# Norms in two halves on three engines, a layer 0 copy and square moved to ScalarE, and half of a layer 1 sum moved to TensorE

## What was changed

A norm works on two halves of four tiles. The statistics of both halves stay on VectorE; the reciprocal is taken for each half, and a `shift` of minus mean times reciprocal is computed for ScalarE. ScalarE normalises tiles 0, 1, 4 and 5, VectorE 2, 6 and 7, GpSimd 3. TensorE takes the tiles in the order 0, 2, 1, 3, 6, 4, 7, 5.

In layer 0's heads, ScalarE copies the transposed sums from PSUM to `token_raw`, from which VectorE divides one step later than before, and ScalarE makes the middle third of the fourth powers, VectorE the outer two.

At the end of a layer 1 feed-forward, ScalarE makes diagonal matrices of the weights of tiles 0 to 3, TensorE runs seven filler matmuls and then multiplies the loaded rows of these tiles by the diagonals, adding the two in PSUM. VectorE sums tiles 4 to 7 as before and adds TensorE's result from PSUM, two tiles at a time.

```diff
--- before.py
+++ after.py
@@ -125,43 +125,87 @@
         mean_var_done = st.sem("mean_var_done")
         sd_done = st.sem("sd_done")
         rstd_done = st.sem("rstd_done")
-        xn_ready = st.sem("xn_ready")
+        shift = st.sb("shift", [P, TILES])
+        shift_done = st.sem("shift_done")
+        by_act = st.sem("by_act")
+        by_pool = st.sem("by_pool")
+        by_dve = st.sem("by_dve")
         turned = st.sem("turned")
         per_half = TILES // HALVES
         over, Stage.over = Stage.over, []
         block = st.block()
 
-        if over:
-            @block.gpsimd
-            def _(pool):
+        @block.gpsimd
+        def _(pool):
+            if over:
                 nc.clear_and_free_semaphores(over)
+            pool.wait_ge(shift_done, 1)
+            pool.tensor_scalar(xn[:, 3, 0:D], core.x[:, 3, :], mean_var[:, 3, 0:1], rstd[:, 3:4],
+                               ALU.subtract, ALU.mult).then_inc(by_pool, 1)
 
         if prefetch is not None:
             @block.sync
             def _(sp):
                 prefetch(sp)
 
+        def half_of(h):
+            return slice(h * per_half, (h + 1) * per_half)
+
         @block.vector
         def _(dve):
-            for t in range(TILES):
-                dve.bn_stats(stats[:, t, :], core.x[:, t, :]).then_inc(stats_done, 1)
-            for t in range(TILES):
-                dve.wait_ge(stats_done, t + 1)
-                dve.bn_aggr(mean_var[:, t, :], stats[:, t, :]).then_inc(mean_var_done, 1)
-            dve.wait_ge(sd_done, 1)
-            dve.reciprocal(rstd[:], sd[:]).then_inc(rstd_done, 1)
-            dve.wait_ge(rstd_done, 1)
-            for t in range(TILES):
+            def stats_of(h):
+                for t in range(h * per_half, (h + 1) * per_half):
+                    dve.bn_stats(stats[:, t, :], core.x[:, t, :]).then_inc(stats_done, 1)
+
+            def mean_var_of(h):
+                for t in range(h * per_half, (h + 1) * per_half):
+                    dve.wait_ge(stats_done, t + 1)
+                    dve.bn_aggr(mean_var[:, t, :], stats[:, t, :]).then_inc(mean_var_done, 1)
+
+            def scales_of(h):
+                at = half_of(h)
+                dve.wait_ge(sd_done, h + 1)
+                dve.reciprocal(rstd[:, at], sd[:, at]).then_inc(rstd_done, 1)
+                dve.wait_ge(rstd_done, h + 1)
+                dve.wait_ge(mean_var_done, (h + 1) * per_half)
+                dve.scalar_tensor_tensor(out=shift[:, at], in0=mean_var[:, at, 0], scalar=-1.0, in1=rstd[:, at],
+                                         op0=ALU.mult, op1=ALU.mult).then_inc(shift_done, 1)
+
+            def normalise(t):
                 dve.tensor_scalar(xn[:, t, 0:D], core.x[:, t, :], mean_var[:, t, 0:1], rstd[:, t:t + 1],
-                                  ALU.subtract, ALU.mult).then_inc(xn_ready, 1)
+                                  ALU.subtract, ALU.mult).then_inc(by_dve, 1)
+
+            stats_of(0)
+            mean_var_of(0)
+            stats_of(1)
+            mean_var_of(1)
+            scales_of(0)
+            normalise(2)
+            scales_of(1)
+            normalise(6)
+            normalise(7)
             for h in range(HALVES):
                 dve.wait_ge(turned, KC * per_half * (h + 1))
                 dve.tensor_copy(core.xnT[:, 1, h * HALF:(h + 1) * HALF], turn[:, 1, h, :])
 
         @block.scalar
         def _(act):
-            act.wait_ge(mean_var_done, TILES)
-            act.activation(sd[:], mean_var[:, :, 1], ACT.Sqrt, bias=core.norm_eps[:]).then_inc(sd_done, 1)
+            def deviation_of(h):
+                at = half_of(h)
+                act.wait_ge(mean_var_done, per_half * (h + 1))
+                act.activation(sd[:, at], mean_var[:, at, 1], ACT.Sqrt, bias=core.norm_eps[:]).then_inc(sd_done, 1)
+
+            def normalise(t):
+                act.wait_ge(shift_done, t // per_half + 1)
+                act.activation(xn[:, t, 0:D], core.x[:, t, :], ACT.Identity, bias=shift[:, t:t + 1],
+                               scale=rstd[:, t:t + 1]).then_inc(by_act, 1)
+
+            deviation_of(0)
+            deviation_of(1)
+            normalise(0)
+            normalise(1)
+            normalise(4)
+            normalise(5)
             for h in range(HALVES):
                 act.wait_ge(turned, KC * per_half * (h + 1))
                 act.copy(core.xnT[:, 0, h * HALF:(h + 1) * HALF], turn[:, 0, h, :])
@@ -172,8 +216,9 @@
             for i in range(WARM):
                 pe.matmul(turn[:, i % KC, (i // KC) % HALVES, :], core.ident[:], core.zeros[:, 0:HALF],
                           start=True, stop=True)
-            for t in range(TILES):
-                pe.wait_ge(xn_ready, t + 1)
+            for t, made, count in ((0, by_act, 1), (2, by_dve, 1), (1, by_act, 2), (3, by_pool, 1),
+                                   (6, by_dve, 2), (4, by_act, 3), (7, by_dve, 3), (5, by_act, 4)):
+                pe.wait_ge(made, count)
                 for c in range(KC):
                     pe.transpose(turn[:, c, t // per_half, (t % per_half) * P:(t % per_half + 1) * P],
                                  xn[:, t, c * P:(c + 1) * P], core.ident[:]).then_inc(turned, 1)
@@ -1055,6 +1100,7 @@
             NF = 6
             fourth = [st.sb(f"fourth{i}", [P, 2, 3 * P]) for i in range(NF)]
             raw = [st.sb(f"raw{i}", [P, SEQ]) for i in range(2)]
+            token_raw = [st.sb(f"token_raw{i}", [P, 2 * P]) for i in range(2)]
             inverse = [st.sb(f"inverse{i}", [P, 2, ROWS]) for i in range(2)]
             ps_s = [st.ps(f"ps_s{i}", [P, 2, HALF]) for i in range(NP)]
...
@@ -1132,7 +1181,7 @@
                 def turn(m):
                     pe.wait_ge(raw_ready, m + 1)
                     if m >= 1:
-                        pe.wait_ge(o_ready, m)
+                        pe.wait_ge(token_raw_ready, m)
                     for t in range(2):
                         tr = pe.transpose(ps_n[:, t * P:(t + 1) * P], raw[m % 2][:, t * P:(t + 1) * P], core.ident[:])
                     tr.then_inc(turned, 1)
@@ -1160,7 +1209,7 @@
 
                 pe.wait_ge(ones_ready, 2)
                 pe.wait_ge(held.out_loaded, 16)
-                for m in range(QUADS + 5):
+                for m in range(QUADS + 6):
                     if m < QUADS:
                         scores(2 * m)
...
@@ -1185,6 +1234,7 @@
                     act.wait_ge(scored, n + 1)
                     if n >= NB:
                         act.wait_ge(fourth_ready, n - NB + 1)
+                        act.wait_ge(middle_ready, n - NB + 1)
                     act.activation(squares[n % NB][:].rearrange("p i k n -> p i (k n)"),
                                    ps_s[n % NP][:, :, 0:3 * P], ACT.Square).then_inc(squared, 1)
 
@@ -1193,21 +1243,38 @@
                     act.copy(oT[:, :, b * SEQ:(b + 1) * SEQ], ps_turn[b % 2].rearrange("p (c n) -> p c n", c=KC))\
                         .then_inc(oT_ready, 1)
 
-                for m in range(QUADS + 5):
+                def take_tokens(m):
+                    act.wait_ge(turned, m + 1)
+                    if m >= 2:
+                        act.wait_ge(o_ready, m - 1)
+                    act.copy(token_raw[m % 2][:], ps_n[:, 0:2 * P]).then_inc(token_raw_ready, 1)
+
+                def middle(n):
+                    act.wait_ge(squared, n + 1)
+                    if n >= NF:
+                        act.wait_ge(summed, (n - NF) // 2 + 1)
+                    act.activation(fourth[n % NF][:, :, P:2 * P], squares[n % NB][:, :, 1, :], ACT.Square)\
+                        .then_inc(middle_ready, 1)
+
+                for m in range(QUADS + 6):
                     if 3 <= m < QUADS + 3:
                         take(m - 3)
+                    if 4 <= m < QUADS + 4:
+                        take_tokens(m - 4)
                     if m < QUADS:
                         square(2 * m)
+                        middle(2 * m)
                         square(2 * m + 1)
-                    if m > QUADS:
-                        take_turned(m - QUADS - 1)
+                        middle(2 * m + 1)
+                    if m > QUADS + 1:
+                        take_turned(m - QUADS - 2)
 
             @block.vector
             def _(dve):
                 def normalise(m):
                     group, b, _ = place(2 * m)
-                    dve.wait_ge(turned, m + 1)
-                    sums = ps_n[:, 0:2 * P].rearrange("p (t j d) -> p t j d", t=2, j=ROWS)
+                    dve.wait_ge(token_raw_ready, m + 1)
+                    sums = token_raw[m % 2][:].rearrange("p (t j d) -> p t j d", t=2, j=ROWS)
                     dve.reciprocal(inverse[m % 2][:], sums[:, :, :, HEAD]).then_inc(inverse_ready, 1)
...
@@ -1226,9 +1293,9 @@
                     dve.wait_ge(masked, n + 1)
                     if n >= NF:
                         dve.wait_ge(summed, (n - NF) // 2 + 1)
-                    sq = squares[n % NB][:].rearrange("p i k n -> p (i k n)")
```

(68 more changed lines are left out.)

## The program it belongs to

```python
def norm(x):                       # before every sublayer, eleven times in all
    return (x - mean(x)) / sqrt(var(x) + 1e-5)

def layer0_attention(q, k, v):     # 16 heads of width 16, per sequence, causal
    a = tril((q @ k.T) ** 4)
    return (a / a.sum(-1)) @ v

def layer1_ffn(x):                 # x + 0.5 * (...), twice
    # 8 experts, each token takes 2 of them, plus one shared expert
    return shared(x) + sum(weight[k] * expert[k](x) for k in range(2))
```

## Baseline

| what | value |
|---|---|
| time, median of 3 runs | 1899.73 us (1899.71 to 1903.91) |
| time of the profiled execution | 1905.51 us |
| its span | 1903.8 us |
| granted TensorE clock, mean | 0.939 |
| TensorE matmul busy | 1661.2 us (87%) |
| VectorE busy | 1219.2 us (64%) |
| ScalarE busy | 830.4 us (44%) |
| GpSimd busy | 559.7 us (29%) |

### Profiler output for the unedited kernel

The page is one execution under the profiler, slowest core; times in us unless marked ns, Lnnn a source line. Parts: engine busy times, 40 slices in busy tenths (PEclk is TensorE's granted clock), DMA queues, the critical chain, the costliest instruction groups (busy, mean ns, idle before and its releaser), DMA issues. The chain is left out here.

```text
span 1903.8 us, 39497 instructions
## 1 busy us (share of the span) xinstructions
PE 1661.2 (87%) x15045; PEld 1102.9 (58%) x15045; DVE 1219.2 (64%) x3344; ACT 830.4 (44%) x1860; POOL 559.7 (29%) x731
## 2 busy tenths in 40 slices
PE   4896799995999996777899999999999897769989
PEld 1454455563557564455476676676676774555556
DVE  7868833344664345846799999998998337743461
ACT  5523512221772222232777777777777202321120
POOL 5532700331551331571321221222221003740000
PEclk9897899996999997888999999999999897989999
DMA  8000002512500614774101101101100316951000
GB/s 331 1 1 1 2 1 73 153 42 92 221 2 19 202 36 148 243 256 176 47 24 36 36 24 36 36 25 36 35 25 25 86 42 210 324 197 40 1 3 22
DMA packets 54126, 157.52 MB, mean 83 GB/s; under 512 B 12565, under 2 KB 27065, under 8 KB 49670
## 3 DMA queue, kind: packets, MB, share of 16 engines
q1 hardware_dynamic: 44054, 129.81, 20.3%
q0 software_dynamic: 9888, 25.20, 4.0%
HBM read 116.34 MB, written 40.48 MB: 82 GB/s over the span
## 5 line engine op out<-in xcount | busy, mean ns | idle before, releaser
L2876 DVE SCALAR_TENSOR_TENSOR l_heads_taps<-l_heads_padded,l2a_conv,l_heads_taps 128x1024 f32<-128x1024 f32 x144 | 184.6, 1291 | 9.2 <-ACT l_heads_taps L2715 7.4
L2479 PE MATMUL l_heads_bank<-xnT,l2a_w 128*128 128x512 f32 x256 | 129.1, 619 | 0.0
L2479 PE MATMUL l_heads_ps_p<-xnT,l2a_w 128*128 128x512 f32 x256 | 127.6, 613 | 0.0
L173 PE MATMUL norm_turn<-zeros,ident 128*128 128x512 f32 x110 | 55.1, 652 | 41.3 <-PEq L67 41.3
L3101 POOL TENSOR_TENSOR l_heads_e<-l2a_table,l_heads_row 128x512 f32<-128x512 f32 x32 | 34.4, 1076 | 180.4 <-DVE l_heads_first L2886 160.3
L164 ACT ACT_TABLE_LOAD x9 | 11.5, 1283 | 167.9 <-PEq L67 167.9
L3112 POOL TENSOR_SCALAR l_heads_rstd<-l_heads_mean_var 128x8 f32<-128x8 f32 x16 | 3.9, 244 | 261.2 <-DVE l_heads_mean_var L2953 261.2
L2017 POOL TENSOR_TENSOR l_heads_e<-l_heads_e,l_heads_inverse 128x128 f32<-128x128 f32 (+1 forms) x128 | 60.7, 506 | 51.6 <-DVE l_heads_inverse L2176 51.6
L2131 ACT ACTIVATE l_heads_e<-l_heads_logit,l_heads_shift 128x128 f32<-128x128 f32 (+1 forms) x128 | 56.6, 444 | 24.0 <-DVE l_heads_shift L2162 24.0
L459 POOL TENSOR_SCALAR l_first_leaf<-l_first_odd,l_first_steps,l_first_halves 128x384 uint16<-128x384 int32 (+1 forms) x72 | 51.8, 761 | 36.3 <-DVE l_first_leaf L619 27.0
L173 PEld LDWEIGHTS norm_turn<-zeros,ident 128*128 128x128 f32 x110 | 22.1, 209 | 69.6 <-issue 69.6
(11 more groups left out here) (698 smaller groups left out, 4523.7 us busy)
## 6 DMA issues: line engine op xcount, KB each, us to landing
l_results<-zeros SPq DMA_DIRECT2D x24, 512.0 KB, 5.8
l_ffn_a_w_in<-in_l_in_w SPq DMA_DIRECT2D x8, 1536.0 KB, 12.3
l_ffn_b_w_in<-in_l_in_w SPq DMA_DIRECT2D x8, 1536.0 KB, 11.2
l2a_w<-in_l_w_heads SPq DMA_DIRECT2D x16, 512.0 KB, 3.7
l_heads_row<-l_rows SPq DMA_DIRECT2D x16, 512.0 KB, 3.7
l_ffn_a_w_out<-in_l_out_w SPq DMA_DIRECT2D x8, 768.0 KB, 10.3
l_ffn_a_w_in<-l_results SPq DMA_DIRECT2D x8, 768.0 KB, 6.6
l_ffn_b_w_out<-in_l_out_w SPq DMA_DIRECT2D x8, 768.0 KB, 9.6
```

The costliest lines, as they stand in the source:

```text
L173: pe.matmul(turn[:, i % KC, (i // KC) % HALVES, :], core.ident[:], core.zeros[:, 0:HALF], start=True, stop=True)
L2479: mm = pe.matmul(out, w[b][:, which, c, :], core.xnT[:, c, half * HALF:(half + 1) * HALF], start=(c == 0), stop=(c == KC - 1))
L2876: dve.scalar_tensor_tensor(out=taps[which][:], in0=padded[which][:, :, j:j + SEQ], scalar=conv[p % 2][:, which, j:j + 1], in1=taps[which][ ...
```

## Forecast, written ahead of the run

The prediction took VectorE to bound the norms, fillers on idle TensorE the two behind layer 1, and ScalarE to fill the changed heads' period. Terms 8.5 + 3 - 1, about 10.5 us less, gave 1889 us, range 1881 to 1897.

## Timing with the edit

Change in run time: -0.41%.

The changed kernel took 1896.53 us, the median of 20 runs (1890.35 to 1903.35); the kernel before, run beside it, took 1904.77 us (1898.27 to 1910.86, 20 runs). The ratio is 0.9959 with a 95% interval of 0.9949 to 0.9969: 7.8 us faster, 5.9 to 9.7 us. The forecast was 10.7 us.

The account below looks back on a forecast made before the run.

Parts of the forecast that it names:

- 8.5 us in nine norms: Norms: nine of eleven should each gain some 0.95 us from earlier tiles, 8.5 us together.
- 3 us at the two norms behind layer 1: Norms behind layer 1's feed-forward: about 2.5 us gained each, summing 0.9 us worse per layer, net 3 us together.
- a loss of 1 us in layer 0's heads: Layer 0's heads: ScalarE's added work fills the period and a longer pipeline costs a little, 1 us worse in all.
- took the period as filled: Layer 0's heads: ScalarE's 1.51 + 0.38 us plus about 1.15 us added fill a group's 3.05 us.
- the longer pipeline: Layer 0's heads: one more pipeline step costs a little at the end, within the 1 us loss.
- the feared wait on its own squares: Heads: waiting ScalarE limits groups to 3.6 us, its late passes cancel the norms' gain, about 1908 us; chance of slower 0.06.
- the time by which the last tile comes earlier: Norms: the last tile's wait and passes take 2.0 us where 2.92 us stood, some 0.95 us less.
- A pass on ScalarE: Norms: each of four normalising passes takes about 0.38 us, the duration of a copy of the same width.
- a later reciprocal and shift: Norms: the last tile waits for these, 0.20 us each plus 0.05 us of gaps, before four ScalarE passes.
- TensorE would take each tile as it comes: Norms: TensorE's fillers end as the first tile comes, so nine norms gain some 0.95 us each.
- TensorE would stay awake: Norms behind layer 1's feed-forward: extra fillers and summing should leave TensorE awake, gaining about 2.5 us each.
- a loss of 0.9 us for each: Layer 1's summing: later rows land late, with eight VectorE operations and two PSUM additions behind them, 0.9 us worse per layer.

## Afterwards

### Why the prediction had the right direction and the wrong reasons

The forecast was 1889 us against 1899.73 us, 10.7 us faster, from 8.5 us in nine norms, 3 us at the two norms behind layer 1 and a loss of 1 us in layer 0's heads. The kernel became 7.8 us faster (ratio 0.9959, 0.9949 to 0.9969). It gained about as much in layer 0's heads as in the norms: in the traces the stretch between the first two norms, which holds the heads, fell from 125.95 to 120.69 us, and seven norms at full TensorE clock fell from 7.76 to 7.02 us each, 5.1 us together. The four norms in which the clock fell gave 1.2 us back in sum. That the totals lie near each other is luck: the heads came out 6.3 us better than forecast, the nine norms 4.9 us worse and the two behind layer 1 about 4.7 us worse.

**The heads: wrong in sign.** The forecast read ScalarE's 1.51 + 0.38 us in a group of 3.05 us, added 1.15 us, and took the period as filled, with nothing to gain. ScalarE neither filled it before nor set it: in each group it stood idle for 1.28 us. The period was half of a ring through four engines, which the timeline of the kernel before shows:

```profile
231.18 0.36 DVE L1215 TENSOR_TENSOR l0a_o<-l_heads_ps_n,l_heads_inverse 128x64 f32<-128x64 f32 x2
...
231.68 0.41 PE L1137 MATMUL l_heads_ps_n<-ident,l_heads_raw 128*128 128x128 f32 x2 [0.97 <-DVE l0a_o L1215]
...
232.02 0.95 PE L1114 MATMUL l_heads_ps_s<-l0a_qkT,l_heads_own_k 32*128 32x256 f32 x16
...
233.87 2.27 POOL L1099 TENSOR_SCALAR_AFFINE_SELECT l_heads_squares<-l_heads_squares 128x256 f32<-128x256 f32 x4 [0.78 <-ACT l_heads_squares L1188]
...
236.17 0.96 DVE L1230 TENSOR_TENSOR l_heads_fourth<-l_heads_squares 128x768 f32<-128x768 f32 x1 [0.30 <-POOL l_heads_squares L1099]
...
237.28 0.36 DVE L1215 TENSOR_TENSOR l0a_o<-l_heads_ps_n,l_heads_inverse 128x64 f32<-128x64 f32 x2
```

VectorE's division releases TensorE's transposes, the scores stand behind them, then come ScalarE's square, GpSimd's masks, VectorE's square and the next division but one: 237.28 - 231.18 = 6.10 us, two groups of 3.05 us. A shorter link shortens the period, until an engine is full. With the move of the middle third alone, VectorE's square takes 0.69 us where 0.96 us stood, and from ScalarE's first square to the last mask are 3.00 us where 3.15 us stood. Two groups took 5.69 us, 0.41 us less.

That is 0.2 us a group, and only the later groups run at this pace. From the first group's scores to the last one's are 48.19 us before and 41.16 us after. Of these 7.0 us the last seven groups gave 1.5 us and the first nine 5.6 us. The part behind the last scores became 1.4 us longer, by the longer pipeline that the forecast had put at a little, and the part ahead of the first scores 0.4 us. In the first groups two things differ. VectorE's first eight squares took 1.13 to 1.15 us and now take 0.69 to 0.93 us. And TensorE, which runs the first scores mostly at the lower clock, gets the full clock back sooner. These are the first 23 us from the first scores, before and after (the third number from the end is the granted clock):

```profile
183.83:206.83 23.00, 20.01 (x200) 13.07 (x200) 16.72 (x24) 11.73 (x18) 17.56 (x25) 0.55 0.01 2
...
182.46:205.46 23.00, 18.90 (x254) 13.78 (x256) 16.01 (x27) 20.96 (x44) 17.86 (x32) 0.85 0.01 2
```

The other profile with the old heads has 0.52 there, and the four others with the middle third on ScalarE have 0.74 to 0.85. At the lower level sixteen scores take 1.68 us, at full clock 0.95 us. No run separates the two effects.

With the move of the middle third alone the stretch took 120.37 us, the whole gain. The copy of the sums alone took 1.45 us off the stretch, where two profiles of the old heads are 1.24 us apart, and nothing more on top of the other move.

In the changed kernel the limit is indeed ScalarE, whose records follow each other without idle time, but at 2.84 us:

```profile
213.44 0.35 ACT L1231 COPY l_heads_raw<-l_heads_ps_o 128x256 f32<-128x256 f32 x1
213.70 0.38 ACT L1250 COPY l_heads_token_raw<-l_heads_ps_n 128x256 f32<-128x256 f32 x1
...
213.96 0.82 ACT L1238 ACTIVATE l_heads_squares<-l_heads_ps_s 128x768 f32<-128x768 f32 x1
...
214.81 0.42 ACT L1256 ACTIVATE l_heads_fourth<-l_heads_squares 128x256 f32<-128x256 f32 x1
...
215.14 0.79 ACT L1238 ACTIVATE l_heads_squares<-l_heads_ps_s 128x768 f32<-128x768 f32 x1
...
215.96 0.42 ACT L1256 ACTIVATE l_heads_fourth<-l_heads_squares 128x256 f32<-128x256 f32 x1
...
216.28 0.35 ACT L1231 COPY l_heads_raw<-l_heads_ps_o 128x256 f32<-128x256 f32 x1
```

The six durations add up to 3.18 us, yet the next group begins after 2.84 us, since neighbouring records overlap. Adding durations overstated ScalarE, and the feared wait on its own squares does not show.

**The norms at full clock: 0.74 us and not 0.95, since TensorE became the limit.** The forecast took the time by which the last tile comes earlier, 0.95 us, for the gain of the norm. The last tile did come 0.92 us earlier, because two errors met. A pass on ScalarE was priced at 0.38 us, the time of a copy; with a scale and a bias per token one took 0.586 us, and four took 2.08 us. But they begin behind the shift of the first half, 3.55 us after the first statistics, where the forecast put all four behind a later reciprocal and shift (about 4.1 us). The step that failed is that TensorE would take each tile as it comes. It starts its sixteen transposes right behind its fillers, 4.37 us after the first statistics in both kernels; fed tile by tile they took 2.67 us before, and without a break 1.93 us after. That is the 0.74 us, and ScalarE's last tile waits 0.29 us for TensorE. Fewer fillers alone do not help at full clock: with three instead of five, GpSimd's one tile, a pass of 1.31 us, was what TensorE waited for last, and these norms took the same 7.02 us. The Trainium skill, page "ScalarE: Activation LUTs", section "What ACT_TABLE_LOAD costs", prices an activation at 186 ns plus 0.833 ns per element and each pointer operand at 93 ns more, which makes an estimate of 585 ns for this pass. The trace agrees with 586 ns.

**How many norms gain: seven, not nine.** In the third and seventh norm the clock fell in the trace of the changed kernel and not in the one before, and they took 8.70 and 8.35 us. For the third this is not the new norm's doing alone: with the old norms and only the heads changed it took 8.46 us. The seventh was slow in all three profiles that have the new norm with five fillers (8.35 to 8.70 us), and neither in the four with the old norm (7.75 to 7.76 us) nor in the one with three fillers (7.03 us); why is not known. A norm whose fillers run at the lower level gains little or nothing from faster tiles, because its transposes stand behind the fillers. In the third norm, with the clock falling at the same point, five fillers meant 8.70 us and three meant 7.02 us.

**The two norms behind layer 1: the wrong step was that TensorE would stay awake.** The forecast gave each of these norms 2.5 us, since extra fillers and the summing on TensorE would keep its clock up until the norm. The summing ended 4.66 us before the first of them, while VectorE still summed the later tiles. The clock fell, the fillers took 7.03 us and the norm 9.51 us, as before; the second took 9.42 us where 9.76 us stood. With five more fillers in that gap, 0.38 us of idle time remained, the granted clock stayed at 1.00 and both norms took 7.04 us. The Trainium skill, page "TensorE: Matmul & The Clock Gate", section "What's actually happening", says that the slow clock is the default and that activity lifts it; the 4.66 us and 0.38 us of idle time, with fillers of 7.03 and 4.53 us behind them, agree.

**Layer 1's summing: no gain, as forecast.** Four of eight tiles left VectorE, but it had nothing to do for 9.54 us until the fifth tile had landed. From the start of the last scatter to the next norm it took 13.45 and 13.04 us before and 13.32 and 14.08 us after, where a loss of 0.9 us for each was forecast.

What is not settled: the timed runs with one part alone (ratio 0.9986, 0.9967 to 1.0005, for the heads, and 0.9962, 0.9943 to 0.998, for the norms) are too scattered to divide the gain; the division rests on the stages of the traces, one profile of each kernel. In the heads, the share of the shorter squares and that of the earlier full clock are not told apart. Why the clock fell in the third norm in some profiles and not in others, behind the same work, was not found.

### What to carry to other kernels

In a pipeline over several engines, follow one buffer around before adding up busy times: if the way from a wait back to itself spans two periods, a shorter link is worth half its saving in each, until some engine has no idle time left, and an engine that is half idle can still be in the ring. Work that comes earlier helps only until the engine behind it runs without a break: here 0.92 us for the tiles became 0.74 us for the norm. Price a moved operation by a row with the same operands, not only the same width. Work that is to keep TensorE's clock up has to reach until the moment that needs it; ending 4.66 us early bought nothing here.

### What the runs showed of the hardware

VectorE and GpSimd slowed each other in the heads. In the trace before, single masks ran from 0.40 to 1.12 us, the long ones while VectorE squared, and VectorE's square took up to 1.15 us beside masks and 0.96 us without one. With only the middle third moved, the four masks of a group took 0.97 and 0.77 us in two pairs, against 2.27 us before. The division of two halves took 0.36 us from PSUM, beside masks too. From the copy in SBUF it took 0.69 us beside masks in the changed kernel, and 0.36 us again in the last groups, behind the last mask. So the token copy made it dearer where it met a mask. The Trainium skill, page "SBUF — State Buffer", section "Who interferes with whom", says that a VectorE instruction with two inputs in SBUF contends with a GpSimd instruction that reads SBUF. These rows agree with it.

The spread from run to run, 13 us for one kernel, goes with TensorE's clock: in the 20 runs of the changed kernel the mean granted clock lay between 0.937 and 0.946, and its correlation with the time was -0.83. A stage that the change does not touch, the first one, ended between 107.8 and 115.5 us in the eight profiles. So effects of 5 us were read from stages here, not from single times.
